# Layer 0's front spread over its attention loop, and position scores stored interleaved by head in two row halves

## The edit

The opening makes the queries of two batches and the first half of keys and values; the rest is put into the loop through `EXTRA`, with its transfers spread over the loop of pairs. A row half of 64 rows is stored and loaded at the width that it needs: of 512 columns, 256 and 512 on even tiles, 384 and 512 on odd ones. Columns are interleaved by head, so the needed ones are contiguous; a transfer carries one half of two units. ScalarE writes the interleaved order while it copies, and VectorE reads it with a stride. The stacked queries of a batch are loaded by one transfer where there were three. The context norm of a later layer is done at later steps of the expert loop. The diff, cut to its core:

```diff
-LEAD, LAG = 7, 2
-EXTRA = {10: "k2.0", 13: "k2.1", 18: "k1.0", 21: "k1.1", 26: "v1.0", 29: "v1.1"}
-STAGE, SKEW = 4, 8
+LEAD = 8
+EXTRA = {1: "ln0.2", 3: "q0.2", 4: "k0.1", 6: "ln0.3", 8: "q0.3", 9: "v0.1", 13: "k2.0", 19: "k2.1", 23: "k1.0", 25: "k1.1",
+         28: "v1.0", 31: "v1.1"}
+LEFT_AT = {7: ("k0", 1, 0), 11: ("k0", 1, 1), 16: ("k2", 2, 0), 20: ("k2", 2, 1), 22: ("k2", 3, 0), 26: ("k2", 3, 1)}
+STAGE, SKEW, ROWS = 6, 8, 64
...
-                for c in range(NPART):
-                    src = bass.AP(qpd.tensor, qpd[n, b].offset, [[NH * S, NPART * DH], [1, NH * S]])
-                    sp.dma_start(QS[c:STACK:NPART, b].rearrange("p h t -> p (h t)"), src).then_inc(qs_loaded[b], 16)
+                src = bass.AP(qpd.tensor, qpd[n, b].offset, [[NH * S, NPART * DH], [0, NPART], [1, NH * S]])
+                sp.dma_start(QS[:, b].rearrange("p h t -> p (h t)"), src).then_inc(qs_loaded[b], 16)
...
+            def halves_of(q):
+
+                g, w = UNITS8[2 * q][2:]
+                return ((0, g, g * (w - ROWS)), (1, g, g * w))
+
+            def store_rel(q, half, g, n):
+
+                rows, to = slice(ROWS * half, ROWS * half + ROWS), relpos[q, half]
+                dst = bass.AP(relpos.tensor, to.offset, [[n, ROWS], [ROWS * n, 2], [1, n]])
+                sp.dma_start(dst, stages[q % 3][rows, :, 512 - n:512]).then_inc(rel_stored[q % 3], 16)
+
+            def load_rel(q, half, g, n):
+
+                rows, at = slice(ROWS * half, ROWS * half + ROWS), 2 * q % SKEW
+                src = bass.AP(relpos.tensor, relpos[q, half].offset + (ROWS - 1) * g, [[n - g, ROWS], [ROWS * n, 2], [1, n]])
+                sp.dma_start(skewed[rows, at:at + 2, 0:n], src).then_inc(rel_loaded[q % (SKEW // 2)], 16)
+
+            for q in range(N8 // 2 + 1):
+                if q < N8 // 2:
+                    emptied(sp, f"qer.{2 * q + 1}")
+                    for half in halves_of(q):
+                        store_rel(q, *half)
+                if q == 0:
                     stack_keys(0, 0)
+                if q >= 1:
+                    sp.wait_ge(rel_stored[(q - 1) % 3], 32 * ((q - 1) // 3 + 1))
+                    if q > SKEW // 2:
+                        sp.wait_ge(min_ready, 2 * q - SKEW)
+                    for half in halves_of(q - 1):
+                        load_rel(q - 1, *half)
+                if q in (1, 7, 9):
+                    store_queries(0, (1, 7, 9).index(q) + 1)
+                if q in (3, 8, 10):
+                    stack_queries(0, (3, 8, 10).index(q) + 1)
+                if q in (2, 11, 12):
+                    store_keys(0, (2, 11, 12).index(q) + 1)
+                if q in (4, 12, 14):
+                    stack_keys(0, (4, 12, 14).index(q) + 1)
...
-                if r >= STAGE:
-                    act.wait_ge(rel_stored[r % STAGE], 16 * (r // STAGE))
-                take(f"qer.{r}", stage[:, r % STAGE, :])
+                q, g = r // 2, UNITS8[r][2]
+                if q >= 3:
+                    act.wait_ge(rel_stored[q % 3], 32 * (q // 3))
+                bank = filled(act, f"qer.{r}")
+                nc.scalar.activation(stages[q % 3][:, r % 2, :].rearrange("p (c g) -> p c g", g=g),
+                                     bank.rearrange("p (g c) -> p c g", g=g), ACT.Copy).then_inc(misc_emptied_a, 1)
...
-                        added = skewed[:, i % SKEW, k * w:(k + 1) * w]
+                        added = skewed[:, i % SKEW, :].rearrange("p (c g) -> p g c", g=g)[:, k, :]
...
-                if 24 <= j < 28:
-                    if j == 24:
+                if 41 <= j < 49:
+                    t = j - 41
+                    if t == 0:
                         dve.wait_ge(ld_ctx, 16)
...
             first_queries(0)
             keys_half("k0", wk0, 0)
+            first_turned(1)
             first_queries(1)
-            first_queries(2)
             keep_busy(8, SC[0])
             pe.wait_ge(es_ready, 1)
-            for r in range(STAGE):
+            for r in range(5):
                 rel(r)
-            first_queries(3)
-            rel(4)
-            keys_half("k0", wk0, 1)
+            loaded(pe, "wv0")
+            value_rows("v0", wv0[:], 0)
             rel(5)
-            loaded(pe, "wv0")
-            for n in range(2):
-                value_rows("v0", wv0[:], n)
             rel(6)
+            rel(7)
```

More of the change, by code:

```diff
@@ L103, in first @@
         m.extend(((f"ln0.{b}", "A"), (f"q0.{b}", "A")))
[L105 to L108, removed]
+    first(0); m.append(("k0.0", "A")); first(1)
+    add("qer", 5, "A")
+    m.extend((("v0.0", "V"), ("qer.5", "A"), ("qer.6", "A"), ("qer.7", "A")))
     for i in range(N8):
@@ L167, in build @@
         arenaB = sb("arenaB", [P, NB8])
-        stage = arenaB[:, 0:STAGE * 512].rearrange("p (n w) -> p n w", n=STAGE)
-        skewed = arenaB[:, STAGE * 512:(STAGE + SKEW) * 512].rearrange("p (n w) -> p n w", n=SKEW)
+        stage4 = arenaB[:, 0:4 * 512].rearrange("p (n w) -> p n w", n=4)
+        skewed = arenaB[:, 4 * 512:(4 + SKEW) * 512].rearrange("p (n w) -> p n w", n=SKEW)
         cwB = arenaA[:, 0:8192].rearrange("p (e t) -> p e t", e=E)
@@ L216, in build @@
         sg = sb("sg", [P, 2, 512])
+        stages = (stage4[:, 0:2, :], stage4[:, 2:4, :], sg)
         sums3, rinv3 = sb("sums3", [P, 2, 2 * NH3]), sb("rinv3", [P, 2, 2 * NH3])
@@ L311, in build @@
         MB = [ps[:, 6, :], ps[:, 7, :]]
-        relpos = dram("relpos", (N8, P, 512), F32)
+        relpos = dram("relpos", (N8 // 2, 2, 2, ROWS, 512), F32)
         qpd = dram("qpd", (2, NB, NPART, DH, NH, S), BF16)
@@ L333, in build @@
                                                       ("kp_stored", "qp_stored", "ks_loaded", "qs_loaded"))
-        rel_stored = [sem(f"rel_stored{i}") for i in range(STAGE)]
-        rel_loaded = [sem(f"rel_loaded{i}") for i in range(SKEW)]
-        rel_masked = sem("rel_masked")
+        rel_stored = [sem(f"rel_stored{i}") for i in range(STAGE // 2)]
+        rel_loaded = [sem(f"rel_loaded{i}") for i in range(SKEW // 2)]
+        rel_masked, rel_cleared = sem("rel_masked"), sem("rel_cleared")
         scores_ready, min_ready, probs_ready = sem("scores_ready"), sem("min_ready"), sem("probs_ready")
@@ L485, in _ @@
             stack_queries(0, 0)
-            store_queries(0, 1)
             store_keys(0, 0)
[L489 to L505, removed]
-                    stack_keys(0, 0)
[L507 to L521, removed]
-                        fetch(n, I[n])
[L523 to L527, removed]
+            def halves_of(q):
+                g, w = UNITS8[2 * q][2:]
+                return ((0, g, g * (w - ROWS)), (1, g, g * w))
@@ new lines, in _ @@
+            for q in range(N8 // 2 + 1):
[4 more added lines that the diff above has]
+                if q == 0:
+                    stack_keys(0, 0)
+                if q >= 1:
[12 more added lines that the diff above has]
+                    stack_keys(0, (4, 12, 14).index(q) + 1)
+                if q == 6:
+                    for n in ("wk2", "wk1", "wv1"):
+                        fetch(n, I[n])
+                if q == 13:
+                    for n in ("b1", "maskf"):
+                        fetch(n, I[n])
@@ L528, in _ @@
                     fetch("bv1", I["bv1"].partition_broadcast(P))
-                if r in (26, 27, 28):
-                    for n in (("wg",), ("wu",), ("wd",))[r - 26]:
+                if q in (15, 16, 17):
+                    for n in (("wg",), ("wu",), ("wd",))[q - 15]:
                         fetch(n, I[n])
@@ L613, in rsqrt, with split_keys @@
                     nc.gpsimd.tensor_tensor(rstd[:, s], veps[:, s], mhalf[:, s], ALU.pow).then_inc(rstd_ready, 1)
-            def split_keys(name, k, parts, i):
+            def split_keys(name, i, part):
+                k, parts = (k2f, k2parts) if name == "k2" else (kf, kparts)
                 s = slice(512 * (i % 2), 512 * (i % 2) + 512)
[L618 to L622, removed]
+                pool.wait_ge(keys_rounded, 2 * i + 1 + part)
+                if part == 0:
+                    emptied(pool, f"{name}.{i % 2}")
+                    nc.gpsimd.tensor_tensor(k[:, s], k[:, s], parts[:, 0, s], ALU.subtract).then_inc(keys_left, 1)
+                else:
+                    nc.gpsimd.tensor_tensor(parts[:, 2, s], k[:, s], parts[:, 1, s], ALU.subtract).then_inc(kparts_ready, 1)
             pool.wait_ge(pool_consts, 1)
@@ L628, in _ @@
                 nc.gpsimd.tensor_tensor(rstd[:, c], veps[:, c], mhalf[:, c], ALU.pow).then_inc(rstd_ready, 1)
-            for i in range(2):
-                split_keys("k0", kf, kparts, i)
+            nc.gpsimd.memset(skewed[0:ROWS, 0:4, 256:512], 0.0).then_inc(rel_cleared, 1)
+            nc.gpsimd.memset(skewed[0:ROWS, 4:8, 384:512], 0.0).then_inc(rel_cleared, 1)
+            for part in range(2):
+                split_keys("k0", 0, part)
+            pool.wait_ge(rel_cleared, 2)
             for r in range(N8):
[L633 to L636, removed]
```

(94 more changed lines are left out.)

## What the kernel has to compute

```python
q = (query @ Wq.T + bq)   # to (B, 16, 256, 8); k and v likewise
QEr = jnp.einsum('bhsd,ld->bhsl', q, Er)
Srel = _skew(QEr)         # row s shifted by 255 - s: column l of QEr becomes column l - (255 - s)
QK = jnp.einsum('bhsd,bhtd->bhst', q, k)
attn = (QK + Srel) / math.sqrt(dh)
attn = jnp.where(causal, attn, -jnp.inf)
out = jnp.einsum('bhst,bhtd->bhsd', softmax(attn), v)
...
# layer 0's feed-forward part: 8 experts, top 2 of them weigh in
h = silu(xt @ W1[e] + b1[e]) * (xt @ W2[e] + b2[e])
y = y + (h @ W3[e] + b3[e]) * cw[:, e:e + 1]
```

## Baseline

| | |
|---|---|
| median of 3 runs | 753.04 us (752.24 to 754.55) |
| profiled execution: time, span | 759.21 us, 757.2 us |
| mean granted TensorE clock | 0.946 |
| busy share of the span: PE, DVE, ACT, POOL | 90%, 70%, 55%, 26% |
| chain that ended last, by engine | PE 57%, DVE 20%, issue 7%, DMA 7%, ACT 5%, SPq 3% |
| stores and loads of position scores | 48 and 48, 256.0 KB each, 4.4 and 4.2 us to landing |
| all DMA packets | 45408, 63.59 MB |
| ScalarE's copy of one unit's position scores (128x512) | 582 ns, mean of those in 30 to 190 us |

### Profiler output for the unedited kernel

The page is one execution under the profiler, slowest core; times in us unless marked ns, Lnnn a source line. Parts: engine busy times, 40 slices in busy tenths (PEclk is TensorE's granted clock), DMA queues, the critical chain, the costliest instruction groups (busy, mean ns, idle before and its releaser), DMA issues.

```text
span 757.2 us, 13671 instructions
## 1 busy us (share of the span) xinstructions
PE 683.0 (90%) x4542; PEld 542.3 (72%) x4542; DVE 530.2 (70%) x1563; ACT 417.4 (55%) x907; POOL 196.9 (26%) x227
## 2 busy tenths in 40 slices
PE   5787999999999999997979999888999999999984
PEld 4476999987866787775869999766753477676763
DVE  7343688857899988468758998547857466666553
ACT  3554778457666665234235555288625576566640
POOL 3213222243335451100100000127813423222301
PEclk9687899979999999999979999989999999999997
DMA  4897998672521200000051001105222000000000
GB/s 133 251 294 220 267 313 280 176 189 72 182 77 64 70 1 29 0 1 1 1 151 45 2 1 36 56 20 183 92 52 60 1 2 2 1 9 2 8 2 15
DMA packets 45408, 63.59 MB, mean 84 GB/s; under 512 B 6146, under 2 KB 26714, under 8 KB 44186
## 3 DMA queue, kind: packets, MB, share of 16 engines
q1 hardware_dynamic: 45338, 62.72, 27.6%
HBM read 44.28 MB, written 16.32 MB: 80 GB/s over the span
## 4 chain that ended last, share of the span: by engine, by line
PE 57%; DVE 20%; issue 7%; DMA 7%; ACT 5%; SPq 3%; POOL 1%; DVEq 0%; POOLq 0%; ACTq 0%
PE ps L1795 8%; PE ps L1946 6%; PE ps L1776 6%; PE ps L1948 5%; PE ps L1947 5%; DMA relpos<-arenaB 4%; PE ps L1696 4%; PE ps L1828 3%; PE ps L1842 2%; DVE PT L1188 2%; DVE hl L1464 2%; PE ps L1761 2%; DVE Sx L1176 2%; DVE PR L1456 1%; PE ps L1894 1%
## 5 line engine op out<-in xcount | busy, mean ns | idle before, releaser
L761 ACT ACTIVATE PR<-Sx,smin 128x256 f32<-128x256 f32 (+1 forms) x264 | 102.3, 447 | 59.4 <-DVE smin L1176 57.6
L1795 PE MATMUL ps<-v,PT 128*128 128x96 f32 x768 | 106.6, 285 | 6.8 <-DVE PT L1188 6.8
L1795 PEld LDWEIGHTS ps<-v,PT 128*128 128x128 f32 x768 | 99.7, 203 | 10.4 <-DVE PT L1188 10.2
L1776 PE MATMUL ps<-in_front,PR 128*128 128x128 f32 x656 | 100.1, 285 | 2.6 <-ACT PR L761 1.5
L1776 PEld LDWEIGHTS ps<-in_front,PR 128*128 128x128 f32 x656 | 76.4, 146 | 16.8 <-issue 11.4
L644 POOL TENSOR_TENSOR wl<-ring,wh 128x256 fp32r<-128x256 f32 x64 | 56.3, 886 | 75.4 <-ACT wh L873 75.4
L1246 DVE TENSOR_REDUCE smin<-ps 128x1 f32<-128x512 f32 x64 | 41.2, 685 | 43.1 <-PE ps L1828 43.1
L1188 DVE COPY PT<-ps 128x512 f32<-128x512 f32 x100 | 68.6, 686 | 2.5 <-PE ps L1776 1.9
L788 ACT ACTIVATE PR<-ps,smin 128x512 f32<-128x512 f32 x64 | 43.4, 682 | 48.7 <-DVE smin L1246 41.2
L613 POOL TENSOR_TENSOR rstd<-veps,mhalf 128x4 f32<-128x4 f32 x16 | 17.2, 1079 | 201.1 <-DVE veps L1086 201.1
L1946 PE MATMUL ps<-xh,wh 128*128 128x512 f32 x160 | 65.2, 407 | 4.1 <-DVE PR L1456 2.1
(11 more groups left out here) (321 smaller groups left out, 1390.2 us busy)
## 6 DMA issues: line engine op xcount, KB each, us to landing
relpos<-arenaB SPq DMA_DIRECT2D x48, 256.0 KB, 4.4
arenaB<-relpos SPq DMA_DIRECT2D x48, 256.0 KB, 4.2
arenaA<-cwd SPq DMA_DIRECT2D x16, 512.0 KB, 5.5
ring<-in_f_dram SPq DMA_DIRECT2D x24, 256.0 KB, 3.9
arenaA<-qpd SPq DMA_DIRECT2D x24, 192.0 KB
arenaA<-kpd SPq DMA_DIRECT2D x24, 192.0 KB
ring<-in_g_dram SPq DMA_DIRECT2D x16, 128.0 KB, 2.5
qpd<-ring SPq DMA_DIRECT2D x8, 192.0 KB, 3.9
```

The lines of the kernel that those rows point to most:

```text
L761: ins = nc.scalar.activation(PR[:, u % 2, k * w:(k + 1) * w], Sx[:, u % 2, k * w:(k + 1) * w], ACT.Exp, bias=smin[:, u % 2, k:k + 1], scal ...
L1776: ins = nc.tensor.transpose(TP[u % 2][:, P * k:P * k + P], PR[:, u % 2, P * k:P * k + P], ident[:])
L1795: ins = nc.tensor.matmul(OB[grp % 2][:, 9 * hh:9 * hh + WIDE], pt, v9[:, a:a + WIDE], start=(jt == 0), stop=(jt == last))
```

## Timing with the edit

New time over old: 1.0116, so slower.

The changed kernel takes 762.85 us (758.62 to 765.30, four runs) against 753.79 us for the kernel before: ratio 1.0116, 95% interval [1.0079, 1.0154]. It is 9 us slower, and the forecast was 13 us faster.

A forecast was written before the change was run, and what follows sets the result against it. DMA transfers were taken to bound layer 0's attention up to about 70 us, TensorE later. Gains of 14, 2 and 1 us less 3 us gave net 14, of which 13 was taken: 740 us, range 731 to 749.

The forecast's parts named there:

- The first 14 units come near the later pace: 14 us regained: Layer 0's attention loop: first 14 of 48 units go from 3.1 us each to near 2.04, regaining 14 us.
- 2 us from late position scores that arrive sooner: Later part of layer 0's attention loop, limited by TensorE: position scores that came late arrive sooner, 2 us gained.
- The 3 us that the forecast charged for the late projections on TensorE: Layer 0's attention loop: projections of the late batches move into its TensorE-bound part, costing about 3 us.
- 4.2 MB less is 15 us of DMA time: Position scores stored and loaded in layer 0: 21.0 of 25.2 MB remain; 4.2 MB at about 285 GB/s is 15 us.
- The way to the other side: Attention loop: doubled ScalarE copy adds 0.4 us in 34 units, 14 us; half the gain stays; slower by over 0.3%: 0.09.
- 1 us from moving the context norm: Expert loop: the context norm moves out of a crowded stretch, 1 us gained.

## Looking back

### Why the prediction was wrong

The main cause of the outcome is a load that nobody counted as part of the change. The rewritten order of transfers fetched two small biases of layer 1 at the fourteenth pair of units, at 96.7 and 98.6 us, where the kernel before had fetched the value bias at 57.6 us. They share a semaphore with the weights `wk1` and `wv1`, so TensorE, which needed only `wk1`, stood at the key projection for 6.1 us until the value bias landed at 104.3 us; all attention units queue behind that projection on TensorE, and unit 21 came 10.8 us later than before, where unit 20 had been 1.2 us late. With the two biases fetched beside their weights, and nothing else altered, the kernel went from 762.85 to 754.96 us (from 1.0116 [1.0079, 1.0154] to 1.0007 [0.9987, 1.0027] of the kernel before). Of the 23 us between the forecast of 740 us and the outcome, this load makes some 8; it is a term that the forecast put at nothing. The other 15 us are gain that did not come. The prediction never read which loads a wait covers; the two moved lines stood in the full diff.

Point by point:

- **The first 14 units come near the later pace: 14 us regained.** This is the step that failed even without the late load. The forecast took these units from 3.1 us each to 2.04, that is from 43.5 us to some 29. They took 44.1 us in the profiled execution of the changed kernel, but 39.1 us in that of the kernel with the context norm put back, whose loop is the same, and 37.2 to 39.0 us in the four kernels whose biases came early: at best 4 to 6 us of the 14 came. The opening got worse first: with the biases early the first unit came 2.5 us later, and unit 3 was 5.1 us late. From there the loop gained, to 7.0 us ahead at unit 17, and then lost it, to 2.7 us behind at unit 26. The gain was not removed work but moved work, and less of it had stood in the opening than the prediction took: the kernel before loaded the stacked keys of batch 3 at 81.5 us already. With the change and the early biases the stacked keys of batches 2 and 3 come at 86.9 and 96.5 us, their queries ahead of them, and loads of position scores in that stretch took up to 8.0 us to land, against 6.4 in the kernel before. With these stacked loads (2.3 MB) left out but for one row each, the slowest took 5.1 us and the loop was still 5.1 us ahead at unit 26. So the moved transfers are what took the lead back in that stretch, by one profiled execution of each kernel. The whole time shows less of it: 752.58 us, ratio 0.9976 [0.9948, 1.0004], because most of the lead was lost again in the last twelve units, half of that at the units behind two updates of x that stood beside GpSimd's masks and took 1.1 us instead of 0.35. What takes the rest there is open, and so is what made the opening worse.
- **2 us from late position scores that arrive sooner.** They arrived later, as the 8.0 against 6.4 us show, until the stacked loads were left out. The 3 us that the forecast charged for the late projections on TensorE were not measured apart.
- **4.2 MB less is 15 us of DMA time.** Shorter rows do help, but less: moving the upper row halves at full width again cost 9.6 us of DMA time and 4 to 5 us of the kernel's (759.03 against 754.96 us). The number of packets hardly fell; the median packet took 65 ns at 1.5 KB against 84 ns at 2 KB, so 25% fewer bytes saved 23%. But the mean packet of 2 KB took 110 ns in the kernel with full-width halves and 100 in the kernel before.
- **Left out of the sum: the masks.** Interleaving by head gave GpSimd's mask an inner walk of two or four elements, and one mask went from 406 to 1242 ns and from 635 to 1563 ns. Masks stand between each landing and the minimum. Walked column by column they took 424 and 1121 ns, and the kernel 752.77 us, 2 to 3 us less than with the biases early alone; the intervals of the two (0.9945 to 0.9995 and 0.9987 to 1.0027) overlap a little, so the size is not sharp.
- **The way to the other side: the interleaved order doubles ScalarE's copy, and the shorter rows move no faster; about 760 us.** Its time is near the measured one by luck alone. ScalarE's copy of a unit took 574 to 581 ns, as before (582), and the shorter rows did move faster. VectorE paid a little: a minimum over 128 columns went from 286 to 380 ns where heads are four elements apart, and stayed at 420 ns over 256 columns where they are two apart.
- **1 us from moving the context norm.** This came, and larger: the expert stretch took 137.9 us in the two profiled executions with the norm in its old place and 134.4 to 135.0 in the five with it moved, some 3 us less. The total with it put back, 761.71 us, does not show it against 762.85; the intervals of the two are wider than that.
- **The range.** 731 to 749 us left 753 us out, as if a shift of many transfers in one issuing order could lose its gain but not turn into a wait. It was too narrow on the slow side.

A page of the Trainium skill bears on the masks. "GPSIMD Engine Reference", section "Performance pitfalls for Q7 kernels", says that reads from SBUF cost about half as much again per element once the step times the element size is over 8 bytes. Here 8-byte steps cost next to nothing (424 against 406 ns a mask), and 16-byte steps cost 77% (1121 against 635 ns), for a mask that is both read and written at that step: the trace agrees that 8 bytes are free and 16 are not, and shows more of a cost. The slow short inner walk is in the runs alone.

### What to carry to other kernels

When transfers are put into another order, list for every wait all the transfers that it counts, and look for the last of them; a weight that is counted on a group's semaphore is there, for whoever waits, only when the group's last load is, be it a bias. Transfers moved out of a crowded stretch must go where the same queues have room, not into the middle of the stream that they were holding up. And a layout that suits the transfer must be costed on every engine that walks it: here it was free on ScalarE and made GpSimd's masks 2.5 to 3 times as long. And look at more than one execution before a stretch is read: here the same loop spent 39.1 and 44.1 us on its first 14 units.

### What the runs showed of the hardware that was not expected

- GpSimd's select (the mask) over 256 or 512 elements per partition took 1242 and 1563 ns with an inner run of two or four elements, and 424 and 1121 ns with an inner run of 128 at steps of 8 and 16 bytes.
- VectorE's minimum over 128 columns took 286 ns at a step of 4 bytes and 380 at 16; over 256 columns at 8 bytes it took 419 to 421, as at 4.
- VectorE's update of x, with two inputs in SBUF, took 0.35 us in 39 of its 56 places in the loops of the seven profiled executions. In the other 17 it ran beside an instruction of GpSimd, 16 times a mask, took 0.38 to 1.17 us, and ended within 0.15 us of that instruction. "SBUF — State Buffer", section "SBUF: two separate sides", in the Trainium skill says that such an instruction and one of GpSimd that reads SBUF exclude each other for their whole length; these 17 places agree. The longer masks make such places longer: with the masks walked by column the longest was 0.52 us.
